# Mixture-of-experts and attention block: a quarter of the row transposes moved from TensorE to VectorE, with four row buffers

### What does this kernel compute?

```python
def _L0_ffn_ref(x, norm_scale, gate_w, gate_b, w1, b1, w2, b2):   # E=32 experts, K=4, H=F=128
    t = _rmsnorm(x, norm_scale)
    g = t @ gate_w.T + gate_b
    vals, idx = jax.lax.top_k(gf, K)
    w = jax.nn.softmax(vals, axis=-1)
    combine = jnp.zeros((T, E)).at[jnp.arange(T)[:, None], idx].add(w)
    h1 = jnp.einsum('th,efh->tef', tf, w1) + b1
    h = _swiglu(h1)            # min(glu,7) * sigmoid(1.702*glu) * (clip(lin,-7,7) + 1)
    hw = h * combine[:, :, None]
    out = jnp.einsum('tef,ehf->th', hw, w2) + combine @ b2
    return x + out.reshape(B, S, H)
...
x = x + 0.5 * _L0_ffn_ref(_layernorm(x), ...)
x = x + _L0_attn_ref(_layernorm(x), ...)
x = x + 0.5 * _L0_ffn_ref(_layernorm(x), ...)
```

### What does the change do?

Four row buffers take the place of two. In all groups but the first of each chunk, three of the four row tiles are loaded and turned as before. The fourth is loaded by four DMAs of 32 partitions each that exchange its 32 by 32 blocks on the way (runs of 128 bytes), and one VectorE transpose, which works inside 32 by 32 blocks, turns it into the same PSUM bank. `blocks_loaded` and `blocks_turned` are its signals. Stores stand seven groups behind loads, not five. At the seam between the chunks the two transposes of TensorE signal apart. The TensorE matmuls on constants ahead of the first expert stage become 36 instead of 18.

```diff
-STORE_LAG = 5
+STORE_LAG = 7
+SQ = 32
+NX = 4
-NIDLE_E = (18, 34)
+NIDLE_E = (36, 34)
...
-        xrow = sb("xrow", [P, 2, GW])
+        xrow = sb("xrow", [P, NX, GW])
...
 # SyncE
-                def load(c, k, r):
-                    t0 = f * (NGF + 3) + c * NG
-                    wait_count(sp, turned, k + (t0 - 4 if c == 0 and isinstance(k, int) and k < 2 else t0 - 1))
-                    sp.dma_start(xrow[:, r, :], xs_v[c][bass.ds(k, 1)].rearrange("g p n -> (g p) n"))\
-                        .then_inc(xrow_loaded[r], 16)
+                def load(c, k, b):
+                    first = isinstance(k, int) and k < NX
+                    alone = isinstance(k, int) and k == 0
+                    t0 = f * (NGF + 4) + c * NG
+                    rows = xs_v[c][bass.ds(k, 1)].rearrange("g p n -> (g p) n")
+                    wait_count(sp, turned, k + (t0 - 6 if first and not c else t0 - 3 if first or not c else t0 - 2))
+                    if alone and c:
+                        sp.wait_ge(blocks_turned, f * (NGF - 2) + NG - NX)
+                    cols = slice(0, GW if alone else GW - H)
+                    sp.dma_start(xrow[:, b, cols], rows[:, cols]).then_inc(xrow_loaded[b], 16)
+                    if not alone:
+                        if first and c:
+                            sp.wait_ge(blocks_turned, f * (NGF - 2) + NG - NX + k)
+                        elif not first:
+                            wait_count(sp, blocks_turned, k + (f * (NGF - 2) + (NG - 1 - NX if c else -NX)))
+                        for j in range(P // SQ):
+                            at = GW - H + j * SQ
+                            sp.dma_start(xrow[j * SQ:(j + 1) * SQ, b, GW - H:GW].rearrange("a (i b) -> a i b", b=SQ),
+                                         rows[:, at:at + SQ].rearrange("(i a) b -> a i b", a=SQ))\
+                                .then_inc(blocks_loaded[b], 16)
...
-                    with sp.Fori(0, (NG - lead) // 2) as i:
-                        for r in range(2):
-                            load(c, i * 2 + (lead + r), r)
-                            store(c, i * 2 + (lead + r - STORE_LAG), (r + STORE_LAG) % 2)
+                    with sp.Fori(0, (NG - lead) // NX) as i:
+                        for r in range(NX):
+                            load(c, i * NX + (lead + r), r)
+                            store(c, i * NX + (1 + r), (1 + r) % 2)
...
 # ScalarE, ahead of the copy to xT
-                        act.wait_ge(turned, k + (t0 + 1))
+                        act.wait_ge(turned, k + (t0 + 1 + second))
+                        wait_count(act, blocks_turned, k + (f * (NGF - 2) - second))
...
 # VectorE
+                    def turn_blocks(n, b, m):
+                        loads = f * (NGF // NX - 2) - second if b == 0 else f * (NGF // NX) + 1
+                        dve.wait_ge(blocks_loaded[b], (m + loads) * (16 * P // SQ))
+                        dve.wait_ge(turned, n + (t0 + 1 + second))
+                        v.transpose(TP[b % 2][:, GW - H:GW], xrow[:, b, GW - H:GW]).then_inc(blocks_turned, 1)
...
                         v.tensor_scalar(glu[:, s, :].rearrange("p (q f) -> p q f", q=GT), h1[:, 0],
                                         LIMIT, None, ALU.min).then_inc(glu_ready, 1)
+                    if live(k, -1, NGF) and not (isinstance(k, int) and (k + 1) % NG == 0):
+                        turn_blocks(k + 1, (r + 1) % NX, m + (r + 1) // NX)
...
 # TensorE
-                    last = turn(TP[r], xrow[:, r, :], GT)
+                    last = turn(TP[r], xrow[:, b, :], GT if alone else GT - 1)
...
                     if rows_last:
-                        turn_hid(k, s)
-                        turn_rows(k, r, m, True)
+                        turn_hid(k, s).then_inc(turned, 1)
                     if live(k, 3, NGF):
...
                         last.then_inc(multiplied, 1)
+                    if rows_last:
+                        turn_rows(k, r, b, m, True)
```

More of the change, by code:

```diff
@@ L252, in build @@
         scattered = [sem(f"scattered{c}") for c in range(NCHUNK)]
-        xrow_loaded = [sem(f"xrow_loaded{r}") for r in range(2)]
+        xrow_loaded = [sem(f"xrow_loaded{r}") for r in range(NX)]
+        blocks_loaded = [sem(f"blocks_loaded{r}") for r in range(NX)]
         turned = sem("turned")
+        blocks_turned = sem("blocks_turned")
         xT_ready = sem("xT_ready")
@@ L361, in experts @@
                 lead = STORE_LAG + 1
+                held = {1: (NG - 4,), 3: (NG - 3,), 4: (NG - 2,), 5: (NG - 1,)}
                 for c in range(NCHUNK):
                     if c:
-                        store(c - 1, NG - STORE_LAG, (NG - STORE_LAG) % 2)
+                        for k in range(NG - STORE_LAG, NG - 4):
+                            store(c - 1, k, k % 2)
                     sp.wait_ge(scattered[c], 16 * PAIRS * (f + 1))
                     for k in range(lead):
[L367 to L371, removed]
-                    with sp.Fori(0, (NG - lead) // 2) as i:
-                        for r in range(2):
-                            load(c, i * 2 + (lead + r), r)
-                            store(c, i * 2 + (lead + r - STORE_LAG), (r + STORE_LAG) % 2)
+                        load(c, k, k % NX)
+                        for n in held.get(k, ()) if c else ():
+                            store(c - 1, n, n % 2)
+                    store(c, 0, 0)
+                    with sp.Fori(0, (NG - lead) // NX) as i:
+                        for r in range(NX):
+                            load(c, i * NX + (lead + r), r)
+                            store(c, i * NX + (1 + r), (1 + r) % 2)
                 for k in range(NG - STORE_LAG, NG):
@@ L469, in keep_to_experts @@
                 elif part >= 2:
-                    pool.wait_ge(turned, f * (NGF + 3) + k + 1)
+                    pool.wait_ge(turned, f * (NGF + 4) + k + (2 if k > NG else 1))
                 elif k > 1:
@@ L616, in experts, with step @@
             def experts(f):
-                g0, t0, m0 = f * NGF, f * (NGF + 3), f * (NGF + 3)
-                def step(k, r, m):
+                g0, t0, m0 = f * NGF, f * (NGF + 4), f * (NGF + 3)
+                def step(k, r, m, second=1):
                     s = 1 - r
                     apart = 1 if isinstance(k, int) and k > NGF else 0
+                    at_seam = isinstance(k, int) and k == NG
                     if live(k, 4, NGF):
@@ L630, in step @@
                     if live(k, 3, NGF):
-                        act.wait_ge(turned, k + (t0 + 1))
+                        act.wait_ge(turned, k + (t0 + 1 if at_seam else t0 + 1 + second))
                         wait_count(act, multiplied, k + (m0 - 2 + apart))
@@ L634, in step @@
                     if live(k, 0, NGF):
-                        act.wait_ge(turned, k + (t0 + 1))
+                        act.wait_ge(turned, k + (t0 + 1 + second))
+                        wait_count(act, blocks_turned, k + (f * (NGF - 2) - second))
                         wait_count(act, multiplied, k + (m0 - 1))
                         a.activation(xT[:, r, :], TP[r], ACT.Copy, bias=1.0).then_inc(xT_ready, 1)
-                sweep(act, 8, NGF, 4, step, steps=4)
+                for k in range(8):
+                    step(k, k % 2, k // 2, second=0)
+                with act.Fori(0, (NG - 8) // 4) as i:
+                    for j in range(4):
+                        step(i * 4 + (8 + j), j % 2, i * 2 + (8 + j) // 2, second=0)
+                for k in range(NG, NG + 4):
+                    step(k, k % 2, k // 2)
+                with act.Fori(0, (NGF - NG - 4) // 4) as i:
+                    for j in range(4):
+                        step(i * 4 + (NG + 4 + j), j % 2, i * 2 + (NG + 4 + j) // 2)
+                for k in range(NGF, NGF + 4):
+                    step(k, k % 2, k // 2)
             def attention(c, n):
@@ L915, in experts, with step @@
             def experts(f):
-                g0, t0, m0 = f * NGF, f * (NGF + 3), f * (NGF + 3)
-                def step(k, r, adding=None):
-                    s = 1 - r
+                g0, t0, m0 = f * NGF, f * (NGF + 4), f * (NGF + 3)
+                def step(k, r, m, second=1, adding=None):
+                    s = 1 - r % 2
                     h1 = H1[s].rearrange("p (q g f) -> p g q f", q=GT, g=2)
@@ L942, in step @@
                         if live(k, 3, NGF):
-                            dve.wait_ge(turned, k + (t0 + 1))
+                            dve.wait_ge(turned, k + (t0 + 1 if isinstance(k, int) and k == NG else t0 + 1 + second))
                         v.scalar_tensor_tensor(hid[:, s, :], lin[:, s, :], 1.0, swish[:, s, :], ALU.add, ALU.mult)\
@@ L953, in experts, with four @@
                 for k in range(4):
[L954 to L960, removed]
+                    step(k, k, 0, second=0)
+                with dve.Fori(0, (NG - 8) // NX) as i:
+                    for j in range(NX):
+                        step(i * NX + (4 + j), j, i + 1, second=0)
```

(37 more changed lines are left out.)

### Where does the old version spend its time?

One profiled execution on the slowest core, in us unless ns is written; L12 is line 12 of the kernel. 1 busy time (PEld: TensorE's weight loads), 2 busy tenths in 40 slices (PEclk: granted clock), 3 DMA queues, 4 the chain that ended last, 5 costly groups with the idle time before them and its releaser, 6 DMA issues. The chain is left out here.

```text
span 863.7 us, 12889 instructions
## 1 busy us (share of the span) xinstructions
PE 556.5 (64%) x3234; PEld 451.7 (52%) x3235; DVE 437.7 (51%) x1243; ACT 350.5 (41%) x752; POOL 505.1 (58%) x551
## 2 busy tenths in 40 slices
PE   7065887888897886545514844688889788754100
PEld 5052366777787675334412533377778677644100
DVE  7855223444455656337683655344445555570522
ACT  5261314545554553635504644155556455421000
POOL 4656666566145556556565666566650666647665
PEclk8556989999999999767556965799999999967555
DMA  8991123445445553111111111245544555421322
GB/s 292 405 367 61 46 82 126 165 153 169 141 154 159 156 157 107 59 41 49 42 44 43 44 47 39 90 152 166 166 159 144 158 165 161 140 81 54 104 65 63
DMA packets 56491, 108.26 MB, mean 125 GB/s; under 512 B 12576, under 2 KB 19968, under 8 KB 56320
## 3 DMA queue, kind: packets, MB, share of 16 engines
q1 hardware_dynamic: 40064, 74.13, 25.4%
q0 software_dynamic: 16384, 33.59, 13.0%
HBM read 51.00 MB, written 56.62 MB: 125 GB/s over the span
## 5 line engine op out<-in xcount | busy, mean ns | idle before, releaser
L560 POOL DMA_INDIRECT YG<-ys,row x256 | 245.9, 961 | 193.6 <-issue 86.2
L535 POOL DMA_INDIRECT xs<-U,row x256 | 248.6, 971 | 146.7 <-issue 66.8
L1242 PE MATMUL PS<-W,xT 128*128 x768 | 186.6, 387 | 1.4 <-issue 0.8
L931 DVE TENSOR_SCALAR glulin<-PS 128x512 f32<-128x512 f32 x96 | 66.4, 691 | 202.8 <-remote 88.7
L1255 PE MATMUL PS<-W,hidT 128*128 x768 | 108.5, 285 | 70.1 <-ACT hidT L633 54.3
L1242 PEld LDWEIGHTS PS<-W,xT 128*128 128x128 f32 x768 | 141.4, 194 | 19.1 <-issue 3.1
L1255 PEld LDWEIGHTS PS<-W,hidT 128*128 128x128 f32 x768 | 97.9, 194 | 92.7 <-issue 90.6
L625 ACT ACTIVATE yrow<-PS 128x512 f32<-128x512 f32 x96 | 57.3, 597 | 171.4 <-remote 81.2
L944 DVE SCALAR_TENSOR_TENSOR hid<-glulin,swish 128x512 f32<-128x512 f32 x96 | 66.6, 694 | 17.9 <-ACT swish L629 12.8
L637 ACT ACTIVATE xT<-PS 128x512 f32<-128x512 f32 x96 | 56.5, 589 | 34.8 <-PE PS L1137 22.0
L629 ACT ACTIVATE swish<-glulin 128x512 f32<-128x512 f32 x96 | 60.4, 630 | 23.4 <-DVE glulin L931 10.0
(11 more groups left out here) (178 smaller groups left out, 700.3 us busy)
## 6 DMA issues: line engine op xcount, KB each, us to landing
xrow<-xs SPq DMA_DIRECT2D x96, 256.0 KB
ys<-yrow SPq DMA_DIRECT2D x96, 256.0 KB
xs<-YG SPq DMA_DIRECT2D x6, 2048.0 KB, 12.4
W<-in_w12T SPq DMA_DIRECT2D x1, 6144.0 KB
xs<-U,row POOLq DMA_INDIRECT x256
YG<-ys,row POOLq DMA_INDIRECT x256
out<-X SPq DMA_DIRECT2D x7, 256.0 KB
X<-in_x SPq DMA_DIRECT2D x4, 256.0 KB, 3.5
```

The lines of the kernel that those rows point to most:

```text
L535: pool.indirect_dma_start(out=xs[c], out_offset=bass.IndirectOffsetOnAxis(ap=row[:, i:i + 1], axis=0), in_=U[:, (c * CT + t) * H:(c * CT + ...
L560: pool.indirect_dma_start(out=YG[:, t * TOPK + k, :], out_offset=None, in_=ys[c], in_offset=bass.IndirectOffsetOnAxis(ap=row[:, i:i + 1], ...
L931: v.tensor_scalar(glu[:, s, :].rearrange("p (q f) -> p q f", q=GT), h1[:, 0], LIMIT, None, ALU.min).then_inc(glu_ready, 1)
L1242: last = te.matmul(h1, xT[:, s, q * P:(q + 1) * P], W[:, bass.ds(es[q], 2 * H)], start=True, stop=True)
```

### How fast was the old version?

| | |
|---|---|
| median of three runs | 860.73 us (857.71 to 867.09) |
| profiled execution | 865.46 us, span 863.7 us, mean granted TensorE clock 0.819 |
| PE (TensorE matmul) | 556.5 us busy, 64% |
| DVE (VectorE) | 437.7 us, 51% |
| ACT (ScalarE) | 350.5 us, 41% |
| POOL (GpSimd) | 505.1 us, 58% |
| DMA | 56,491 packets, 108.26 MB, mean 125 GB/s |
| first expert stage | about 126 to 350 us |
| second expert stage | about 556 to 780 us |

### Faster or slower?

The kernel now needs 0.98% more time.

The changed kernel took 871.5 us, the median of 15 runs (867.87 to 879.26); the kernel before, run beside it, 864.64 us (857.71 to 868.75). The ratio is 1.0098, with a 95% interval of 1.0066 to 1.0130: about 1% slower, where 1% faster was forecast. The profiled execution of after took 868.19 us, its span is 866.5 us, and its mean granted TensorE clock is 0.816.

The account below looks back on a forecast made before the run. The prediction took TensorE to come first in the expert stages. From 860.7 us it took off 10 us of transposes and added 3 us for longer interruptions from added DMA work: 854 us, range 838 to 876.

Parts of the forecast that it names:

- 92 x 0.11 = 10 us: Expert stages: one 0.11 us row transpose taken off TensorE in 92 of 96 groups saves 10 us.
- 0.9 us a group: Expert stages, 160 to 230 us: groups take 4.4 us, about 0.9 us being interruptions, TensorE waiting for hidT or nothing visible.
- The cost of the block loads: DMA engines: 512 packets of 128 bytes at 40 ns add 1.3 us a group; should fit, 3 us taken back.
- VectorE's part: Expert groups: VectorE's added transpose, 0.2 to 0.3 us, stays off the path; hid is ready over 2 us early.
- The warm-up: Before the first expert stage: 18 added matmuls, about 4 us, are absorbed by a later 4.35 us wait for hid.
- The two further buffers bring little: Row buffers: little gain, as hardly any wait in the steady stage is for a row load.
- The strongest way to the other side: DMA queues: small packets cost like large, 2.8 us a group; half the groups lose 0.6 us over the saving, 885 us.

### Why was the prediction wrong?

The forecast was 854 us, 10 us of saving less 3 us of cost. Measured were 871.5 us, 1.0% over the 864.64 us of the kernel before run beside it. The main cause is in two halves. First, the saving was worth nothing: with only the saving added to the new buffers and signals (no work for VectorE, no separate loads), the kernel went from 1.0032 to 1.0033 of the time before, give or take 4 us. Second, the four DMAs a group that load the fourth tile in blocks cost 6 to 7 us: with them replaced by one plain DMA, and VectorE's transposes kept, the kernel took 865.05 us, a ratio of 1.0019 where the change has 1.0098.

- **The step that failed: "92 x 0.11 = 10 us" off the time, because TensorE comes first in the expert stages.** The 0.11 us are right; in the stretch in which GpSimd issues no DMA a group fell from 3.49 to 3.38 us. But such groups are under half: of 94 distances between w2 products, 41 were under 3.75 us before. In 31 places of that trace the other engines, and in the end TensorE too, waited for a signal of TensorE that was seen 1 to 3.5 us late. The forecast had this loss before its eyes, 0.9 us a group, and set it aside as something that would stay the same whatever TensorE saved. It did not: with three tiles turned instead of four, TensorE stood idle for 71.4 us of the two expert stages where it had been 63.7. Its granted clock was lower as well, in nine stretches at 1.2 GHz in the two stages where there had been five, seven of them right after it had stood idle for 2.1 to 2.8 us. The mean clock over 12 runs each was 0.8142 with the saving and 0.8201 without, worth up to 5 us (an estimate from these means). Together they can account even for the 4 to 6 us that the fast groups promised; no run parts them. With GpSimd's indirect DMAs left out, the clock stayed at 2.4 GHz in the stages, nearly all groups took 3.49 us, or 3.38 with three tiles turned, and the same saving brought 8.1 us (694.43 to 686.33).
- **The cost of the block loads was put on the wrong resource.** The forecast assumed 40 ns for a packet of 128 bytes, with no row behind it, reckoned 1.3 us a group on the DMA engines, and took 3 us back for it. Read packet by packet in the trace, they took 12.7 ns each, 0.41 us a group for each of 16 engines, and the hardware queue's busy time rose by 0.24 us a group in all. What is short is SyncE's time to issue: 0.34 to 0.46 us for a DMA whatever it carries, in the stretch without GpSimd's DMAs, and six of them a group fill 2.7 us of 3.4. SyncE waited 154.7 us for outputs to store in the kernel before, and 28.8 us in the changed one. Four plain DMAs of 512-byte packets in place of the block loads, a quarter of the packets, took 869.82 us (1.0088), as slow as the change; one plain DMA took 865.05 us. The Trainium skill, page "DMA: Bandwidth & Descriptors", section "Bandwidth", has as a rule that transfers under 64 KB are descriptor-dominated. It stands there beside the time of single transfers that GpSimd issued, and no run here times one by itself. What decided here was the number of DMAs: with 32 packets in a DMA of 16 KB where there had been 128 the kernel's time stayed, and with one DMA in place of four it fell.
- **How six issues a group become 6 us is shown in part.** Stores stand behind loads: the mean time from a finished yrow to its store's issue grew from under 0.2 to 2.8 us, and ScalarE waited 13.3 us for stores where it had waited for none. With GpSimd's DMAs left out, the whole change took 4.9 us more than the saving alone (691.23 against 686.33). There the path is seen: in eight groups ScalarE's yrow waited for a late store, hidT came late behind it, and these groups were 5.9 us longer in all. But in the full kernel four output buffers, which remove those waits, gave back only 1.2 us by the medians (870.35 us), which is not told apart from nothing. What else the added DMAs delay beside GpSimd's stays open. Moving the block loads or the stores to another engine's queue wasn't tried, and no run parts the issues from the 64 more semaphore packets a group that come with them.
- **VectorE's part was right in its outcome.** Its transpose took 325 ns (0.2 to 0.3 were estimated), and with it in place and one plain load the kernel was no slower than with the saving alone (1.0019 and 1.0033). One reading behind it was wrong: in the kernel before hid was ready 1.5 us before TensorE turned it, not over 2 (done at 239.24, turned at 240.71), and 1.0 us in the changed one. The Trainium skill, page "VectorE: DVE Perf Modes", section "The three transpose paths", gives 311 ns for 128x128 in bf16 into SBUF; this case's 325 ns for 32-bit floats into PSUM is close to it.
- **The warm-up was half right.** Eighteen more matmuls were to be absorbed by a later wait of 4.35 us for hid. Against the kernel before they were: the first w2 product came at 141.8 and 141.9 us. But the changed kernel with 18 took 869.24 us, 0.36% less than with 36, with an interval that just reaches zero, and in its trace the way from the warm-up to the first w2 product was 1.1 us shorter. Why less was absorbed in the new kernel isn't shown.
- **"The two further buffers bring little" was right**: the kernel with the new buffers, signals, later stores and warm-up, and nothing else of the change, took 1.0032 of the time before.
- The strongest way to the other side, queues filled by small packets, named the right part of the change with the wrong mechanism: packets of 128 bytes took 12.7 ns, not as long as the large ones (98.9 ns for 2 KB in the kernel before). The measured time lies inside the range of 838 to 876 us, but by costs that the forecast did not have.

### What carries over to other kernels?

Before a saving on the busiest engine is multiplied by the number of rounds, count the rounds in which that engine is back to back; the distance between two of its operations from round to round shows it at once. Where the distances fall into two classes, find out what makes the slow class first, as it can be worth far more (here 40 us a stage, against at most 5). Compare the granted clock of the two kernels too: waits that grow on TensorE can take back in clock what was saved in work. And count the DMAs that one queue issues in a round: here an issue took 0.34 to 0.46 us, and six DMAs a group in place of three cost the kernel 6 to 7 us, whatever they carried.

### What did the runs show of the hardware that was not expected?

- While GpSimd has indirect DMAs under way, TensorE's signals reached ScalarE and VectorE up to 3.5 us late in the kernel before, in 26 of 31 places both within 0.11 us. With those DMAs left out of the kernel with the new buffers and the old loads, the first expert stage fell from 203.0 to 163.4 us, from 16 places with a yrow over 0.3 us late to one. What in the indirect DMAs does it isn't shown: leaving them out takes their issue, their traffic and their packets away together.
- A packet of 128 bytes in a block load is cheap: 12.7 ns of an engine's time in the mean, against 85.7 ns for one of 1.5 KB. The queue had 52,992 more packets in all (93,056 against 40,064; 5,888 of them carry 4 bytes for a semaphore), for 22 us more of its time over 16 engines, after what the larger packets gave back.
- SyncE's time to issue a DMA didn't go with the number or size of its packets: 0.46 us each for four DMAs of 32 packets or of 128 packets, 0.43 us for one of 128 packets of 1.5 KB, in the stretch in which GpSimd issues nothing.
- In the midst of a busy stage an idle time of 2 to 3 us on TensorE was in some places followed by a stretch at 1.2 GHz. With three tiles turned, after 2.80 us of idling, the granted clock was 0.50 from 602.3 to 605.7 us, and a w2 product took 2.07 us instead of 1.05. The stage's granted clock was 0.94.
